# Floor, 1/127 and inverse of the second weight's scales on GpSimd, the int8 product one turn later, and a reordered last phase

## The chip, the cores and the metric

The kernel runs on the 8 cores of one Trainium2 chip. Each core takes one of the 8 batch entries and works alone: the cores exchange nothing. The metric is the device time in microseconds (us) of the slowest core. Before the change it is 277.48 us, the median of 3 runs (276.61 to 277.54).

The engines have short names in the profile: PE is TensorE (PEld its weight loads), DVE is VectorE, ACT is ScalarE, POOL is GpSimd, SP is SyncE, which here issues nearly all DMAs.

## The reference

For one batch entry `x` is 512 x 2048 and everything is float32:

```python
# first layer: a dense product plus a low-rank one, its A chosen by a label
y = x @ weight.T + (x @ lora_A[label]) @ lora_B_w.T * 0.5     # 2048 x 2048 weight, rank 32
# second layer: symmetric int8 quantisation, per row of y and per row of the second weight
def quantise(v):
    scale = clip(max(abs(v), axis=-1), 1e-8, None) / 127
    return clip(round(v / scale), -128, 127), scale
y_int, y_scale = quantise(y)
w2_int, w2_scale = quantise(ffn_weight)                       # 2048 x 2048
out = x + (y_int @ w2_int.T) * y_scale * w2_scale.T
```

Two products of 512 x 2048 x 2048 must be computed, and between them the largest absolute value of every row of `y`. The second weight has to be quantised row by row as well: its largest value per row, the scale (floor 1e-8, times 1/127), the inverse of the scale, and the product with the inverse, rounded to int8.

## The kernel before, in words

**Blocks.** Both weights come in 16 blocks of 128 output rows. A block of the first weight `w` is 128 x 2176 float32 (with its LoRA rows), a block of the second, `w2`, is 128 x 2048, transposed: the 128 rows that need a scale lie along the free axis. The profile shortens names, so that tiles `w_raw` and `w2_raw` both read `w_raw`, `w2_scale` reads `w_scale`, `w2_part` reads `w_part`, `w2_inverse` reads `w_inverse`, `w2_bytes` reads `w_bytes` and `w2_ints` reads `w_ints`.

**First product.** A float32 product is made of 3 products of halves: each block is scaled by a power of two and split into a high and a low f16 part (`w_high` on ACT, L377; `w_low` on DVE, L541). The power comes from the sum of absolute values of the block: ACT sums over the free axis (`w_sum`, L372), POOL takes the largest over the partitions (`w_over_partitions`, L323, one column), DVE makes the power (`w_scales`, L532 to L537). Then PE runs 48 matmuls (`products`, L790 to L792). Blocks 13 to 15 are worked in two halves of 256 columns, so there are 19 units. ACT takes each unit out of PSUM (`take_y`), DVE keeps a running largest value (`y_largest`, L577).

**Second weight beside it.** From block 4 of `w` on, each turn of the loop also handles block j = k - 4 of `w2`. The chain of a block is: DVE largest absolute value over the free axis (`w2_largest`, L582), POOL largest over the partitions (L328, 128 columns), DVE floor and 1/127 (L588), DVE reciprocal (L590), DVE product into int8 (L594), ACT int8 to bf16 (`round_w2`, L394). SP loads the blocks into two slots; block j may be loaded once the int8 product of block j - 2 is done.

**Last phase.** Blocks 12 to 15 of `w2` are handled after the loop. Between them stand the scales of `y` (`half_scales`, `quantise`, `y_to_ints`, each for half of the 512 rows; PE turns the maxima with `turn_tops` and spreads the factors with `spread_factors`) and the 16 output units of 128 x 512 (`out_unit` on PE, 16 matmuls L844; `finish` on DVE, L628 and L633; a store by SP, L298). Units 0 to 7 need blocks 0 to 7 of `w2`, units 8 to 11 need blocks 8 to 11, units 12 to 15 need blocks 12 to 15. Four PSUM banks take the units in turn, so PE may start unit n only when DVE has taken unit n - 4.

**What sets the order.** The program is written engine by engine, in the order in which each is to run; semaphores carry the rest. An engine that waits holds everything written behind it.

On POOL the build puts rows that the kernel's text does not have: the `ISA` rows without operands that carry the line of the instruction behind them (L307 and L323 before the change). In the trace they are the instruction MODIFY_POOL_CONFIG; each names one of two code libraries of GpSimd, number 0 ahead of iota, tensor_scalar and tensor_tensor, number 1 ahead of partition_all_reduce.

## Time and profile before

| what | value |
|---|---|
| median of 3 runs | 277.48 us |
| the profiled execution's own time | 276.66 us |
| its span, on the slowest core (core 5) | 274.9 us |
| PE busy | 250.2 us (91%) |
| DVE busy | 218.9 us (80%) |
| ACT busy | 144.4 us (53%) |
| POOL busy | 32.1 us (12%), 39 instructions |
| one turn of the loop (L594 to L594 on DVE, 76.26 to 86.20) | 9.94 us |
| DMA, mean over the span | 173 GB/s |

The span runs from the first to the last instruction of the core; the execution's own time is 1.8 us longer. Busy time says how long an engine worked, not whether anybody waited for it: for that the idle time and its releaser have to be read, and the order in which the instructions stand.

### The profile page before, as it was taken

Reading aid. Unit: us, or ns where it says so; the run is one execution under the profiler, and the core shown is the slowest. Engines: PE = TensorE matmul, PEld = TensorE weight load, DVE = VectorE, ACT = ScalarE, POOL = GpSimd, SP = SyncE. Lnnn points to the kernel's source line nnn. Section 1 sums busy time; section 2 is a strip of 40 time slices with the busy share of each in tenths; the row PEclk is TensorE's granted clock in tenths of the full one; section 3 lists DMA queues with packets and bytes.
Section 4 is the critical chain, followed back from the end, with each engine's and each line's share of the span. In section 5 each row is a group of like instructions: output and inputs, shape, how many; then the busy total and the mean of one; then the engine's idle time right before and its main releaser. Section 6 shows DMA issues by size and latency. Waiting matters only on the chain.

```text
span 274.9 us, 3210 instructions; the slowest of 8 cores (266.4 to 274.9 us)
## 1 busy us (share of the span) xinstructions
PE 250.2 (91%) x1257; PEld 142.4 (52%) x1257; DVE 218.9 (80%) x251; ACT 144.4 (53%) x150; POOL 32.1 (12%) x39
## 2 busy tenths in 40 slices
PE   0599999999999999999999999777999989599992
PEld 0387778764444444444444448656984434234440
DVE  1464798999999999999999999989899199864442
ACT  2696839467386687678679669443363062200000
POOL 0110000012131311212122131111011000100000
PEclk9999999999999999999999999979999999869998
DMA  6997070792434855855765675044402994042222
GB/s 96 309 320 244 7 289 35 224 306 103 163 141 176 277 196 171 303 173 178 279 212 191 229 241 200 30 153 155 143 12 104 296 355 163 0 152 78 79 76 78
DMA packets 9743, 47.66 MB, mean 173 GB/s; under 512 B 1216, under 2 KB 1216, under 8 KB 5376
## 3 DMA queue, kind: packets, MB, share of 16 engines
q1 hardware_dynamic: 9648, 47.19, 50.8%
q0 software_dynamic: 80, 0.26, 0.3%
q8 instruction: 10, 0.16, 0.2%
q14 instruction: 5, 0.04, 0.1%
HBM read 43.25 MB, written 4.19 MB: 173 GB/s over the span
## 4 chain that ended last, share of the span: by engine, by line
DVE 49%; issue 19%; PE 11%; DMA 8%; ACT 4%; POOL 4%; SPq 3%; POOLq 0%; DVEq 0%
DVE w_part L582 11%; PE bank L844 11%; DVE w_halves L541 11%; DMA w_raw<-w 8%; DVE w_inverse L590 5%; DVE w_bytes L594 4%; POOL w_scale L328 4%; DVE y_tops L577 4%; DVE x_halves L522 3%; DVE x_raw L517 2%; DVE y L618 2%; DVE b_stack L493 2%; ACT x_abs L349 1%; DVE w_scale L588 1%; SPq L261 1%
## 5 line engine op out<-in xcount | busy, mean ns | idle before, releaser
L790 PE MATMUL bank<-x_halves,w_halves 128*128 128x512 f16 (+1 forms) x240 | 81.6, 340 | 4.1 <-DVE w_halves L541 4.1
L791 PE MATMUL bank<-x_halves,w_halves 128*128 128x512 f16 (+1 forms) x240 | 81.5, 339 | 0.0
L792 PE MATMUL bank<-x_halves,w_halves 128*128 128x512 f16 (+1 forms) x240 | 81.4, 339 | 0.0
L844 PE MATMUL bank<-w_ints,y_ints 128*128 128x512 bf16 x256 | 59.0, 393 | 4.0 <-DVE result L628 3.1
L844 PEld LDWEIGHTS bank<-w_ints,y_ints 128*128 128x128 bf16 x256 | 25.5, 101 | 36.3 <-issue 5.2
L394 ACT ACTIVATE w_ints<-w_bytes 128x2048 bf16<-128x2048 int8 x16 | 30.4, 1900 | 25.0 <-DVE w_bytes L594 25.0
L377 ACT ACTIVATE w_halves<-w_raw,w_factor 128x2048 f16<-128x2048 f32 x13 | 26.0, 2001 | 24.8 <-DVE w_factor L537 24.8
L594 DVE TENSOR_TENSOR w_bytes<-w_raw,w_inverse 128x2048 int8<-128x2048 f32 x16 | 36.7, 2292 | 0.6
L582 DVE TENSOR_REDUCE w_part<-w_raw 128x128 f32<-128x2048 f32 x16 | 36.4, 2277 | 0.0
L790 PEld LDWEIGHTS bank<-x_halves,w_halves 128*128 128x128 f16 x240 | 23.7, 99 | 24.3 <-issue 6.9
L792 PEld LDWEIGHTS bank<-x_halves,w_halves 128*128 128x128 f16 x240 | 23.7, 99 | 18.4
L791 PEld LDWEIGHTS bank<-x_halves,w_halves 128*128 128x128 f16 x240 | 23.7, 99 | 17.2
L541 DVE SCALAR_TENSOR_TENSOR w_halves<-w_raw,w_factor,w_halves 128x2048 f16<-128x2048 f32 x13 | 30.5, 2345 | 0.0
L323 POOL PARTITION_ALL_REDUCE w_all<-w_top x13 | 18.2, 1400 | 96.2 <-ACT w_ints L372 53.7
L628 DVE SCALAR_TENSOR_TENSOR result<-bank,y_scale,w_scale 128x512 f32<-128x512 f32 x16 | 12.0, 748 | 15.6 <-PE bank L844 15.6
L372 ACT ACTIVATE w_ints<-w_raw 128x2048 bf16<-128x2048 f32 x11 | 21.0, 1909 | 5.7 <-DMA w_raw<-w 5.7
L328 POOL PARTITION_ALL_REDUCE w_scale<-w_part x16 | 11.4, 711 | 93.8 <-DVE w_part L582 93.8
L730 PE MATMUL bank<-early_high,w_early 128*128 128x512 f32 x32 | 11.0, 463 | 9.8 <-ACT early_high L346 9.7
L633 DVE TENSOR_TENSOR result<-result,x_again 128x512 f32<-128x512 f32 x16 | 11.1, 692 | 6.5 <-DMA x_again<-x 5.9
L590 DVE RECIPROCAL w_inverse<-w_scale 128x128 f32<-128x128 f32 x16 | 15.3, 953 | 0.6
L400 ACT ACTIVATE y_ints<-y 128x1024 bf16<-128x1024 int8 x8 | 8.3, 1055 | 14.0 <-DVE y L618 13.7
L353 ACT ACTIVATE x_halves<-x_raw 128x1024 f16<-128x1024 f32 x8 | 8.4, 1053 | 11.8 <-DVE x_raw L517 11.8
(88 smaller groups left out, 273.1 us busy)
## 6 DMA issues: line engine op xcount, KB each, us to landing
w_raw<-w SPq DMA_DIRECT2D x16, 1024.0 KB, 5.0
w_raw<-w SPq DMA_DIRECT2D x14, 1088.0 KB, 6.3
x_raw<-xt SPq DMA_DIRECT2D x8, 512.0 KB, 11.0
x_again<-x SPq DMA_DIRECT2D x4, 1024.0 KB, 14.1
out<-result SPq DMA_DIRECT2D x16, 256.0 KB, 2.0
w_raw<-w SPq DMA_DIRECT2D x6, 256.0 KB, 8.8
w_raw<-w SPq DMA_DIRECT2D x2, 320.0 KB, 17.4
labels<-label SPq DMA_DIRECT2D x1, 0.5 KB, 8.9
```

Of the source, the lines that this page charges most:

```text
L328: nc.gpsimd.partition_all_reduce(w2_scale[:, j * P:(j + 1) * P], w2_part[:, j % 2, :], P, bass.bass_isa.ReduceOp.max).then_inc(w2_top_read ...
L372: copy(scratch(k), w_block(k).rearrange("p (c n) -> p c n", c=C), ACT.Abs, accum_out=w_top[:, k:k + 1]).then_inc(w_top_ready, 1)
L377: copy(half(k, 0), w_block(k), ACT.Copy, scale=w_factor[:, k:k + 1]).then_inc(w_high_ready, 1)
L394: copy(w2_ints[:, q, :, m * P:(m + 1) * P].rearrange("p (c l) n -> p c l n", l=2), w2_bytes[:, :, :, :].rearrange("p c n l -> p c l n"), A ...
L541: v.scalar_tensor_tensor(out=half(k, 1), in0=w_block(k), scalar=w_factor[:, k:k + 1], in1=half(k, 0), op0=ALU.mult, op1=ALU.subtract).then ...
L582: v.tensor_reduce(w2_part[:, j % 2, :], w2_raw[:, at, :, :, :].rearrange("p c n l -> p n c l"), AX_XY, ALU.max, apply_absolute_value=True) ...
L590: step(v.reciprocal(w2_inverse[:, j % 2, :], scale))
L594: v.tensor_tensor(w2_bytes[:, :, :, :], w2_raw[:, j % RAW_SLOTS, :, :, :], w2_inverse[:, j % 2, :].unsqueeze(1).unsqueeze(3).to_broadcast( ...
L790: mm(bank, wh[:, c, :], x_halves[:, 0, c, cols], start=c == 0, stop=False)
L791: mm(bank, wh[:, c, :], x_halves[:, 1, c, cols], start=False, stop=False)
L792: mm(bank, wl[:, c, :], x_halves[:, 0, c, cols], start=False, stop=False)
L844: last = mm(bank[:, :], y_ints[:, c, t * P:(t + 1) * P], w2_ints[:, q, c, :], start=c == 0, stop=c == C - 1)
```

## The change

It has three parts.

1. After the largest value over the partitions, POOL itself does the floor and the 1/127 (one tensor_scalar on 128 x 128), and then the inverse as a tensor_tensor of the scale and a tile `minus_one` full of -1 with the operation `pow`. DVE loses its tensor_scalar and its reciprocal. The tile `minus_one` is filled once.
2. DVE's int8 product of a block is written one turn later, ahead of the next block's `w2_largest`; ACT's `round_w2` moves with it.
3. The last phase is in another order: the last two turns are written out, `w_scales(15)` stands ahead of `w_low(14)`, `w2` blocks 12 to 15 are interleaved with `quantise` and `finish` in another way, the loads of blocks 14 and 15 stand behind the stores of output units 1 and 3, and `turn_tops` and `spread_factors` stand at other columns of the units.

```diff
+        minus_one = at("minus_one", [P, P], F32, at_w + 15 * K)
...
-            for j in range(NB - LAG, NB):
-                load_w2(j)
+            load_w2(12)
+            load_w2(13)
...
             for n, (q, t) in enumerate(out_units):
+                if n == 2:
+                    load_w2(14)
+                elif n == 4:
+                    load_w2(15)
...
             def w2_over_partitions(j):
                 pool.wait_ge(w2_part_ready, j + 1)
-                nc.gpsimd.partition_all_reduce(w2_scale[:, j * P:(j + 1) * P], w2_part[:, j % 2, :], P,
-                                               bass.bass_isa.ReduceOp.max).then_inc(w2_top_ready, 1)
+                scale = w2_scale[:, j * P:(j + 1) * P]
+                step(nc.gpsimd.partition_all_reduce(scale, w2_part[:, j % 2, :], P, bass.bass_isa.ReduceOp.max))
+                step.settle()
+                step(nc.gpsimd.tensor_scalar(scale, scale, EPS, 1.0 / Q_MAX, ALU.max, ALU.mult))
+                step.settle()
+                if j >= 2:
+                    pool.wait_ge(w2_scaled, j - 1)
+                nc.gpsimd.tensor_tensor(w2_inverse[:, j % 2, :], scale, minus_one[:, :], ALU.pow).then_inc(w2_inverse_ready, 1)
...
+            pool.wait_ge(early_used, EARLY)
+            step(nc.gpsimd.memset(minus_one[:, :], -1.0))
...
             def w2_scales(j):
-                scale = w2_scale[:, j * P:(j + 1) * P]
-                dve.wait_ge(w2_top_ready, j + 1)
-                step(v.tensor_scalar(scale, scale, EPS, 1.0 / Q_MAX, ALU.max, ALU.mult))
-                step.settle()
-                step(v.reciprocal(w2_inverse[:, j % 2, :], scale))
-                step.settle()
+                dve.wait_ge(w2_inverse_ready, j + 1)
...
-            for k in range(LAG, NB):
+            for k in range(LAG, NB - 2):
...
+                if k > LAG:
+                    w2_scales(k - LAG - 1)
                 w2_largest(k - LAG)
-                if k + 1 < NB:
-                    w_scales(k + 1)
-                w2_scales(k - LAG)
+                w_scales(k + 1)
+            w_scales(15)
+            w_low(14)
+            b_low(14)
+            y_largest(11)
+            w_low(15)
+            b_low(15)
+            y_largest(12)
+            w2_scales(9)
+            w2_largest(10)
...
-                products(u, {half_done[0]: {6: lambda: turn_tops(0)}, half_done[0] + 1: {6: lambda: spread_factors(0)}}.get(u))
+                products(u, {half_done[0]: {9: lambda: turn_tops(0)}, half_done[0] + 1: {2: lambda: spread_factors(0)}}.get(u))
...
-                out_unit(n, {0: {12: lambda: turn_tops(1)}, 1: {10: lambda: spread_factors(1)}}.get(n))
+                out_unit(n, {0: {12: lambda: turn_tops(1)}, 1: {5: lambda: spread_factors(1)}}.get(n))
```

**POOL, from the first partition reduction on, before.** `w_all` and `w_top` belong to the first weight, `w_scale` and `w_part` to the second; the bare `ISA` row loads code.

```order
L323 ISA
L323 ISA w_all<-w_top 128x1 [waits w_top_ready] x3
L328 ISA w_scale<-w_part 128x128 [waits w2_part_ready]
L323 ISA w_all<-w_top 128x1 [waits w_top_ready]
L328 ISA w_scale<-w_part 128x128 [waits w2_part_ready]
```

The same place after the change, to the end of block 1 and the beginning of block 2.

```order
L328 ISA
L328 ISA w_all<-w_top 128x1 [waits w_top_ready] x2
L345 MEMSET minus_one 128x128 [waits early_used]
L328 ISA w_all<-w_top 128x1 [waits w_top_ready]
L334 ISA w_scale<-w_part 128x128 [waits w2_part_ready]
L336 ISA
L336 TENSOR_SCALAR w_scale<-w_scale 128x128 [waits pool_step]
L340 TENSOR_TENSOR w_inverse<-w_scale,minus_one 128x128 [waits pool_step]
L328 ISA
L328 ISA w_all<-w_top 128x1 [waits w_top_ready]
L334 ISA w_scale<-w_part 128x128 [waits w2_part_ready]
L336 ISA
```

Before, one bare row stands ahead of all 29 partition reductions. After, a bare row stands ahead of the tensor_scalar of each of the 16 blocks, and another ahead of the next partition reduction, 15 of these: 31 bare rows more.

**DVE, one turn of the loop, before.**

```order
L541 SCALAR_TENSOR_TENSOR w_halves_65<-w_raw,w_factor,w_halves_65 128x2048 [waits w_high_ready]
L493 SCALAR_TENSOR_TENSOR b_stack<-w_raw,w_factor,b_stack 64x128 [waits b_high_ready]
L577 TENSOR_TENSOR y_tops<-abs_ps,y_tops 128x512 [waits y_tops_ready,y_abs_ready]
L582 TENSOR_REDUCE w_part<-w_raw 128x128 [waits w2_loaded0]
L532 TENSOR_SCALAR w_power<-w_all 128x1 [waits w_all_ready]
L535 TENSOR_SCALAR w_unscale<-w_power 128x1 [waits dve_step]
L537 RECIPROCAL w_factor<-w_unscale 128x1 [waits dve_step]
L588 TENSOR_SCALAR w_scale<-w_scale 128x128 [waits w2_top_ready]
L590 RECIPROCAL w_inverse<-w_scale 128x128 [waits dve_step]
L594 TENSOR_TENSOR w_bytes<-w_raw,w_inverse 128x2048 [waits w2_rounded,dve_step]
```

One turn after the change.

```order
L558 SCALAR_TENSOR_TENSOR w_halves_65<-w_raw,w_factor,w_halves_65 128x2048 [waits w_high_ready]
L510 SCALAR_TENSOR_TENSOR b_stack<-w_raw,w_factor,b_stack 64x128 [waits b_high_ready]
L594 TENSOR_TENSOR y_tops<-abs_ps,y_tops 128x512 [waits y_tops_ready,y_abs_ready]
L606 TENSOR_TENSOR w_bytes<-w_raw,w_inverse 128x2048 [waits w2_rounded,w2_inverse_ready]
L599 TENSOR_REDUCE w_part<-w_raw 128x128 [waits w2_loaded0]
L549 TENSOR_SCALAR w_power<-w_all 128x1 [waits w_all_ready]
L552 TENSOR_SCALAR w_unscale<-w_power 128x1 [waits dve_step]
L554 RECIPROCAL w_factor<-w_unscale 128x1 [waits dve_step]
```

Two instructions are gone, and the int8 product (now L606, of the block before) stands ahead of the block's own reduction (now L599), with a wait for POOL's inverse.

**DVE, the last two blocks of the first weight, after the change.** It begins with the power of `w` block 15.

```order
L549 TENSOR_SCALAR w_power<-w_all 128x1 [waits w_all_ready]
L552 TENSOR_SCALAR w_unscale<-w_power 128x1 [waits dve_step]
L554 RECIPROCAL w_factor<-w_unscale 128x1 [waits dve_step]
L558 SCALAR_TENSOR_TENSOR w_halves_67<-w_raw,w_factor,w_halves_67 128x2048 [waits w_high_ready]
L510 SCALAR_TENSOR_TENSOR b_stack<-w_raw,w_factor,b_stack 64x128 [waits b_high_ready]
L594 TENSOR_TENSOR y_tops<-abs_ps,y_tops 128x512 [waits y_tops_ready,y_abs_ready]
L558 SCALAR_TENSOR_TENSOR w_halves_65<-w_raw,w_factor,w_halves_65 128x2048 [waits w_high_ready]
L510 SCALAR_TENSOR_TENSOR b_stack<-w_raw,w_factor,b_stack 64x128 [waits b_high_ready]
L594 TENSOR_TENSOR y_tops<-abs_ps,y_tops 128x512 [waits y_tops_ready,y_abs_ready]
L606 TENSOR_TENSOR w_bytes<-w_raw,w_inverse 128x2048 [waits w2_rounded,w2_inverse_ready]
L599 TENSOR_REDUCE w_part<-w_raw 128x128 [waits w2_loaded0]
```

The last reduction here is that of `w2` block 10, for which POOL waits; six instructions and the int8 product of block 9 now stand between it and the scales of `w` block 15.

## Rows read from the trace of the kernel before

**Rows 1.** Windows, core 5: length, busy time and instructions of each engine, clock, DMA.
```profile
0.00:12.20 12.20, 2.44 (x5) 1.55 (x6) 3.35 (x5) 4.89 (x6) 0.20 (x5) 1.00 0.81 186
66.00:186.00 120.00, 115.93 (x596) 58.91 (x594) 112.39 (x121) 80.58 (x82) 25.13 (x23) 0.99 0.54 190
186.00:275.00 89.00, 78.05 (x428) 42.27 (x426) 60.06 (x73) 20.71 (x21) 2.81 (x4) 0.95 0.37 131
236.00:244.00 8.00, 4.98 (x12) 1.79 (x13) 7.70 (x9) 1.91 (x1) 0.00 (x0) 0.63 0.26 97
```

**Rows 2.** Timeline of one turn on DVE: start, duration, line, shapes, idle before.
```profile
86.20 2.29 DVE L594 TENSOR_TENSOR w_bytes<-w_raw,w_inverse 128x2048 int8<-128x2048 f32 x1
88.41 2.35 DVE L541 SCALAR_TENSOR_TENSOR w_halves<-w_raw,w_factor,w_halves 128x2048 f16<-128x2048 f32 x1
91.17 0.69 DVE L577 TENSOR_TENSOR y_tops<-abs_ps,y_tops 128x512 f32<-128x512 f32 x1
91.77 2.28 DVE L582 TENSOR_REDUCE w_part<-w_raw 128x128 f32<-128x2048 f32 x1
94.89 0.23 DVE L588 TENSOR_SCALAR w_scale<-w_scale 128x128 f32<-128x128 f32 x1 [0.39 <-POOL w_scale L328]
95.15 0.95 DVE L590 RECIPROCAL w_inverse<-w_scale 128x128 f32<-128x128 f32 x1
```

**Rows 3.** Groups by line: count, busy us and mean ns, idle before.
```profile
L590 DVE RECIPROCAL w_inverse<-w_scale 128x128 f32<-128x128 f32 x16 | 15.3, 953 | 0.6
L588 DVE TENSOR_SCALAR w_scale<-w_scale 128x128 f32<-128x128 f32 x16 | 3.6, 226 | 6.5 <-POOL w_scale L328 6.5
```

**Rows 4.** Timeline of POOL around the first turns.
```profile
45.03 0.60 POOL L323 PARTITION_ALL_REDUCE w_all<-w_top  x1 [29.87 <-ACT w_halves L372]
...
66.81 2.26 POOL L323 PARTITION_ALL_REDUCE w_all<-w_top  x1 [7.51 <-ACT w_ints L372]
74.24 0.73 POOL L328 PARTITION_ALL_REDUCE w_scale<-w_part  x1 [5.18 <-DVE w_part L582]
78.91 2.12 POOL L323 PARTITION_ALL_REDUCE w_all<-w_top  x1 [3.94 <-ACT w_ints L372]
84.20 0.71 POOL L328 PARTITION_ALL_REDUCE w_scale<-w_part  x1 [3.17 <-DVE w_part L582]
```

**Rows 5.** The code load at L307: records of the line, core 5.
```profile
L307 POOLq MODIFY_POOL_CONFIG  x2: 11/11/11, 0.8 to 0.8; - x2
```

**Rows 6.** Timeline of POOL at the start, core 5.
```profile
12.19 0.13 POOL L307 IOTA lane<- 128x1 int32 x1 [11.75 <-issue]
12.28 0.19 POOL L308 MEMSET ident<- 128x128 f32 x1
12.63 0.29 POOL L310 TENSOR_SCALAR_AFFINE_SELECT ident<-ident 128x128 f32<-128x128 f32 x1 [0.16 <-POOL ident L308]
13.37 0.19 POOL L316 TENSOR_TENSOR a_row<-a_row,lane 128x1 int32<-128x1 int32 x1
```

**Rows 7.** The same instruction on core 2, where it came latest.
```profile
13.18 0.13 POOL L307 IOTA lane<- 128x1 int32 x1 [12.74 <-issue]
```

**Rows 8.** The second code load, ahead of the first partition reduction, core 5.
```profile
L323 POOLq MODIFY_POOL_CONFIG  x2: 37/37/37, 15.4 to 15.5; - x2
```

**Rows 9.** DMA issues of the page: count, KB each, median us to landing.
```profile
w_raw<-w SPq DMA_DIRECT2D x16, 1024.0 KB, 5.0
x_raw<-xt SPq DMA_DIRECT2D x8, 512.0 KB, 11.0
```

**Rows 10.** Timeline of the end on PE and DVE.
```profile
239.02 30.72 PE L844 MATMUL bank<-w_ints,y_ints 128*128 128x512 bf16 x128 [3.09 <-DVE result L628]
...
245.61 0.75 DVE L628 SCALAR_TENSOR_TENSOR result<-bank,y_scale,w_scale 128x512 f32<-128x512 f32 x1 [1.76 <-PE bank L844]
249.06 0.75 DVE L628 SCALAR_TENSOR_TENSOR result<-bank,y_scale,w_scale 128x512 f32<-128x512 f32 x1 [1.97 <-PE bank L844]
...
270.57 0.69 DVE L633 TENSOR_TENSOR result<-result,x_again 128x512 f32<-128x512 f32 x1
```

**Rows 11.** Timeline of ACT in a turn: the high half, and its wait.
```profile
84.59 2.00 ACT L377 ACTIVATE w_halves<-w_raw,w_factor 128x2048 f16<-128x2048 f32 x1 [2.82 <-DVE w_factor L537]
```

More of the change, by code:

```diff
@@ L699, in _ @@
             y_largest(17)
-            w2_scales(13)
+            w2_largest(12)
             y_largest(18)
-            w2_largest(14)
             half_scales(1)
-            finish(0)
             quantise(2)
             quantise(3)
+            finish(0)
+            w2_scales(12)
+            w2_largest(13)
             finish(1)
             finish(2)
+            w2_scales(13)
+            w2_largest(14)
+            finish(3)
+            finish(4)
             w2_scales(14)
-            finish(3)
             w2_largest(15)
+            finish(5)
+            finish(6)
             w2_scales(15)
-            for n in range(4, len(out_units)):
+            for n in range(7, len(out_units)):
                 finish(n)
```

21 lines of the change are left out of this document (12 added, 9 removed).

## The prediction

> **What bounds the kernel now.** I read the busy time by stretches first [rows 1]. In the loop over the weight blocks (66 to 186 us) PE is busy 115.93 of 120 us and DVE 112.39: a turn takes 9.94 us, set by 48 matmuls, with DVE close behind. In the last phase (186 to 275 us) PE is busy 78.05 of 89 us; it idles 10.95, of which 5.3 lie behind its last matmul (239.02 + 30.72, [rows 10]). Next I read one turn on DVE [rows 2] and the groups by line [rows 3], for what leaves DVE: a floor of 0.23 us and a reciprocal of 0.95 per block. Last I read POOL. It works 25.13 of the 120 us of the loop [rows 1] and looks free; but its timeline [rows 4] and the order of its instructions have to be read together, because the change turns one code load per kernel into two per block.
>
> What a code load costs can be read once. The two records at L307 last 11 ns, at 0.8 us [rows 5]; the iota behind them, which waits for no other engine, begins at 12.19 us on core 5 and at 13.18 on core 2 [rows 6, 7]. So POOL does nothing for 11.4 us (12.19 - 0.8) behind a load, 12.4 on the worst core. The second load of the kernel, at 15.4 us [rows 8], cost nothing, since POOL then waited for the first block until 45.03 [rows 4]. The busy table counts neither.
>
> **The change part by part.**
>
> *DVE's two instructions go.* 16 x (0.23 + 0.95) = 18.9 us [rows 3] and their hand-overs leave DVE. In the loop PE has the longer queue, so this is worth nothing there; in the last phase it can be worth at most what PE idles ahead of its end, 10.95 - 5.3 = 5.7 us.
>
> *POOL's new block.* Per block POOL now does: load library 1; `w_all` of the next first-weight block, 0.60 undisturbed [rows 4]; the 128-column reduction, 0.71 [rows 4]; load library 0; tensor_scalar on 128 x 128, for which the nearest row is the affine select of that shape, 0.29 [rows 6]; pow; and some 0.2 of hand-overs (0.16 stands ahead of the affine select). The order shows 31 loads more than before.
>
> For a load the range is: above, 12.4 us (core 2); below, the start was a busy stretch, in which 512 KB took 11.0 us to land where 1024 KB take 5.0 at the median of the `w2` loads [rows 9], 21.5 against 4.9 ns per KB. Were a load nothing but transfer, it would take 11.4 x 4.9 / 21.5 = 2.6 us in a quiet stretch. I take the row of the operation itself, 11.4.
>
> The Trainium skill (GPSIMD Engine Reference, section 2.1) says that the first call behind a freshly loaded kernel pays about 6 us with no visible instruction. The gap here is of that kind but nearly twice as long [rows 6]; with 5.95 for 11.4 the sum below would be 518 us.
>
> For pow no row exists. Below, a plain pass over 128 x 128, 0.29 us [rows 6]. Above, each of the 128 columns costing a whole one-column tensor_tensor of 0.19 [rows 6]: 24.1 us. A power is a chain of arithmetic per element, so not a plain pass, and it is one instruction, so not 128 of them; on DVE even the division takes 0.95 against 0.23 for the plain op [rows 3]. Neither end has a claim, and I take the middle, 12.2.
>
> The same page (section 3.1) gives about 2.6 cycles per element at 1.2 GHz for a two-input operation on GpSimd, an add. Were pow as cheap, it would be an estimated 0.28 us per block, and the sum 497; no row shows a power, and that case is rival C.
>
> *The period.* 2 x 11.4 + 0.60 + 0.71 + 0.29 + 0.2 + 12.2 = 36.8 us per block, where PE needs 9.94. Does anything else lie in that cycle? When pow of block j - 1 ends, POOL begins to load library 1 (11.4). In that time DVE does the int8 product (2.29) and the reduction of block j (2.28) [rows 2], 4.6 us: hidden. The block of `w` asked for by `w_all` was summed by ACT long before. Behind `w_all`, while library 0 loads, DVE makes the power, ACT the high half (2.0) [rows 11] and DVE the low half (2.35): about 5.5, hidden too. The loads of `w2` land in 5.0 us [rows 9] a period ahead. PE has 9.94 us of work per 36.8. So POOL alone sets the pace, and no other part of the change is on the path while it does: the memset of `minus_one` (0.19, in a wait of 7.51 [rows 4, 6]), ACT's later rounding, the moved columns of `turn_tops` and `spread_factors`, and the two `w2` loads behind stores, which is 5.0 us of landing beside 36. If POOL were quick, their cover would be gone and those 5.0 would be seen twice at most.
>
> *The hand-over at block 10.* POOL needs the reduction of `w2` block 10, which DVE now reaches only behind `w_scales(15)`, and that waits for POOL's `w_all` of the same turn. Behind it stand, by rows 2: power 0.6, low half 2.35 and LoRA rows 0.4, maximum 0.69, the same again (3.4), int8 product 2.29, reduction 2.28: 12 us in which POOL idles, once.
>
> *The sum.* Block 0's partition reduction still starts at 74.24 [rows 4]. Block 0's inverse: 74.24 + 0.73 + 11.4 + 0.5 + 12.2 = 99.1. Fifteen periods: 552.0, less 5 x 0.6 since the last five blocks have no `w_all`, plus 12: block 15's inverse at 660.1. From there: int8 product 2.3; DVE stands at output unit 7, and its taking (0.75) lets PE begin unit 11; five units at 3.45 each (245.61 to 249.06, [rows 10]) are 17.3; finish 1.5; the last store, as before, 3.6 (274.9 - 271.26). That is 25.4, so the span is 685.5. TensorE's granted clock showed 0.63 in the stretch behind a wait of 3.09 us [rows 1, 10]; were all five units at half speed, 17 us would be added, which goes into the range. With the 1.8 us outside the span (276.66 against 274.9) the profiled execution would take **687 us**; that of before is 0.8 under the median of its runs, which changes nothing here.
>
> With s for a load and p for pow the sum is 138.7 + 31 s + 16 p, valid while POOL sets the pace. Its corners: s = 11.4, p = 0.29: 497; s = 12.4, p = 24.1: 909; s = 2.6, p = 24.1: 605.
>
> **The rivals.**
>
> *B, loads shorter in the loop.* In the new loop the queues are nearly quiet (2.1 MB per 36.8 us is 58 GB/s, against 186 at the start [rows 1]). With half of the row, 5.7 us, the time is 138.7 + 177 + 195 = 511. For it: code must come over the same DMA engines. Against it: those engines were busy 0.81 of the start, not all of it, and no row shows a load elsewhere.
>
> *C, pow a plain pass.* Time 497. For it: POOL's other 128 x 128 passes take 0.19 to 0.29 [rows 6]. Against it: GpSimd has no reciprocal row anywhere, and a power by a series is many passes.
>
> *D, not slower.* Loads and pow are both near their lower ends. The cycle on POOL then goes through DVE: int8 product and reduction 4.57, partition reduction 0.71, 0.5, one load, pow. It stays under 9.94 as long as s + p is under 4.2 us; with 2.6 + 0.3 it is 8.7, PE keeps the pace, and the last phase may give up to the 5.7 us: 271 us. From 4.2 on every microsecond of s + p lengthens each of 16 turns. For it: only the quiet-stretch bound. Against it: the 11.4 us on core 5, seen on core 2 as 12.4.
>
> *E, the change does not do what it says:* the load is skipped if the code is still there. But the rows alternate between two libraries, so each finds the other one's code; for this to hold, both would have to fit side by side, and then D's time follows. It is within D's chance.
>
> A POOL instruction can also be held by DVE: the one-column reduction takes 0.60 alone and 2.12 where it starts 0.44 into the low half [rows 2, 4]. In the forecast these DVE passes fall into the loads; at most 2.3 us per block, 37 us, would be added.
>
> **How the numbers follow.** POOL bound with both prices within reach of the values taken (s 9 to 12.4, p 6 to 24): 0.65; B 0.18; C 0.12; D with E 0.03; something between D and a slowdown that can be told, 0.02. The forecast is 687. For the range I leave out the cheapest of B and C, where both prices are low at once (about 0.1), and the corner above 880 (0.05): 490 to 880. A measurement of this kernel tells 0.5% (1.4 us) from no change. Slower by over that: 0.96; within: 0.02; faster: 0.02.
>
> **What would show it.** Right: POOL's timeline has gaps of 8 to 12 us ahead of each tensor_scalar and each reduction behind a pow, put down to no other engine; DVE and PE wait for POOL in every turn; `w_bytes` starts every 37 us or so; PE busy falls under half. The groups by line give pow's mean directly. Wrong: gaps of a few us (B or D); pow under 1 us (C); turns near 10 us (D); or DVE or a DMA named where I name POOL. The single wait at block 10 should be about 12 us on POOL, put down to the reduction of block 10. The tail from the last inverse to the end should be 25 us, up to 43 at the lower clock.

## The result

The changed kernel takes 714.95 us (median of 4 runs, 714.42 to 720.08), the kernel before 277.51 (4 runs, 276.61 to 277.86). The ratio is 2.585, with a 95% interval of 2.576 to 2.593. The profiled execution took 715.05 us itself, with a span of 713.2. The forecast was 687, in a range of 490 to 880: POOL does set the pace and the time fell near the number, but two of the sum's prices were wrong in opposite directions. In one of the ten runs behind 277.77 us below and in one of the six behind 271.57, the cores of one die showed a lower granted clock (about 0.82 to 0.88) and the run took over 309 us: the medians count it, the ratios do not.

### The profile after

The page of the changed kernel: busy time, the chain that ended last, and the groups by line (count, busy us and mean ns, idle time before and its releaser).

```profile
PE 278.2 (39%) x1257; PEld 149.8 (21%) x1257; DVE 201.8 (28%) x219; ACT 144.4 (20%) x150; POOL 366.1 (51%) x72
...
POOL 48%; issue 32%; DVE 8%; DMA 4%; POOLq 3%; PE 3%; SPq 1%; ACT 1%; DVEq 0%
...
L340 POOL TENSOR_TENSOR w_inverse<-w_scale,minus_one 128x128 f32<-128x128 f32 x16 | 333.4, 20835 | 1.3
L817 PE MATMUL bank<-x_halves,w_halves 128*128 128x512 f16 (+1 forms) x240 | 90.6, 377 | 262.8 <-DVE w_halves L558 262.8
L606 DVE TENSOR_TENSOR w_bytes<-w_raw,w_inverse 128x2048 int8<-128x2048 f32 x16 | 36.7, 2292 | 403.0 <-POOL w_inverse L340 403.0
...
L336 POOL TENSOR_SCALAR w_scale<-w_scale 128x128 f32<-128x128 f32 x16 | 11.0, 687 | 147.0 <-issue 147.0
```

The first group is the power: 16 times 20.84 us, 333 us on one engine for 128 x 128 numbers, which DVE's reciprocal made in 0.95 [rows 3]. The last is the floor, and its idle time is worth more than its work: POOL stood 147.0 us ahead of it "issue", for no other engine. A chain that reads POOL 48% and issue 32% says the same in one line: four fifths of the span are the power and something on POOL that the busy table does not count. The int8 product on DVE waited 403.0 us for the inverse.

That something shows in POOL's timeline (start, duration, line, shapes, idle before). Block 0, and the turns of blocks 1, 10 and 12:

```profile
1.09 0.14 POOL L312 IOTA lane<- 128x1 int32 x1 [0.65 <-POOLq L916]
...
74.66 0.73 POOL L334 PARTITION_ALL_REDUCE w_scale<-w_part  x1 [5.18 <-DVE w_part L599]
82.20 0.69 POOL L336 TENSOR_SCALAR w_scale<-w_scale 128x128 f32<-128x128 f32 x1 [6.81 <-issue]
82.97 20.83 POOL L340 TENSOR_TENSOR w_inverse<-w_scale,minus_one 128x128 f32<-128x128 f32 x1
109.81 0.38 POOL L328 PARTITION_ALL_REDUCE w_all<-w_top  x1 [6.01 <-issue]
110.11 0.80 POOL L334 PARTITION_ALL_REDUCE w_scale<-w_part  x1
119.60 0.69 POOL L336 TENSOR_SCALAR w_scale<-w_scale 128x128 f32<-128x128 f32 x1 [8.69 <-issue]
120.37 20.84 POOL L340 TENSOR_TENSOR w_inverse<-w_scale,minus_one 128x128 f32<-128x128 f32 x1
...
461.71 0.73 POOL L334 PARTITION_ALL_REDUCE w_scale<-w_part  x1 [11.79 <-DVE w_part L599]
...
537.08 0.72 POOL L334 PARTITION_ALL_REDUCE w_scale<-w_part  x1 [9.84 <-DVE w_part L599]
551.43 0.69 POOL L336 TENSOR_SCALAR w_scale<-w_scale 128x128 f32<-128x128 f32 x1 [13.63 <-issue]
```

The change between the two libraries stands in every turn. The load of library 1, ahead of a partition maximum, takes 5.8 to 6.0 us wherever POOL waits for nothing else (82.2 us over 14). The load of library 0, ahead of the floor, takes 6.81 to 13.63, 9.19 on average (147.0 / 16). The row of block 0 answers to rows 4, where the same reduction began at 74.24. The first row answers to rows 6 and is a surprise: the iota that began at 12.19 there begins at 1.09 here.

What one turn looks like on DVE, from the inverse of block 0 on (same columns); it answers to rows 2:

```profile
103.84 2.29 DVE L606 TENSOR_TENSOR w_bytes<-w_raw,w_inverse 128x2048 int8<-128x2048 f32 x1 [23.29 <-POOL w_inverse L340]
106.05 2.28 DVE L599 TENSOR_REDUCE w_part<-w_raw 128x128 f32<-128x2048 f32 x1
110.22 0.15 DVE L549 TENSOR_SCALAR w_power<-w_all 128x1 int32<-128x1 int32 x1 [1.90 <-POOL w_all L328]
...
112.83 2.35 DVE L558 SCALAR_TENSOR_TENSOR w_halves<-w_raw,w_factor,w_halves 128x2048 f16<-128x2048 f32 x1 [2.07 <-ACT w_halves L390]
```

DVE's product and reduction lie inside the load of library 1 (103.80 to 109.81) and its low half inside that of library 0 (110.91 to 119.60). The next row of that line stands at 141.24: a turn of 37.40 us, where the loop before had 9.94.

Windows of the changed kernel (length, busy time of PE, PEld, DVE, ACT, POOL, granted clock, DMA share, GB/s): one turn, then a stretch behind PE's idle time, then the long load of library 0 at block 12, beside which x_again (4 MB, issued from 529.96 us on) is loaded.

```profile
97.20:134.60 37.40, 13.31 (x49) 5.42 (x49) 8.36 (x8) 7.25 (x7) 22.62 (x5) 0.64 0.18 58
...
111.00:119.60 8.60, 4.27 (x11) 1.51 (x12) 3.40 (x3) 6.88 (x7) 0.00 (x0) 0.50 0.50 151
538.00:551.40 13.40, 13.40 (x66) 6.41 (x65) 7.01 (x11) 4.23 (x4) 0.00 (x0) 1.00 0.85 264
```

PE works 13.31 of 37.40 us. In the 8.60 us behind its idle time the granted clock is 0.50, that is 1.2 GHz; its work still ends long before POOL's.

### The profile page after: what moved, and what is told of

The parts are those of the page before. It is cut to its first block, busy times and chain, and to the rows that moved or that the text cites. A ratio compares the mean times of both kernels' runs of the same rounds, so it can differ in the third digit from the quotient of the medians.

```text
span 713.2 us, 3287 instructions; the slowest of 8 cores (694.4 to 713.2 us)
## 1 busy us (share of the span) xinstructions
PE 278.2 (39%) x1257; PEld 149.8 (21%) x1257; DVE 201.8 (28%) x219; ACT 144.4 (20%) x150; POOL 366.1 (51%) x72
## 4 chain that ended last, share of the span: by engine, by line
POOL 48%; issue 32%; DVE 8%; DMA 4%; POOLq 3%; PE 3%; SPq 1%; ACT 1%; DVEq 0%
POOL w_inverse L340 44%; POOLq L94 3%; PE bank L871 3%; DMA x_raw<-xt 2%; DVE w_part L599 2%; POOL w_scale L334 2%; POOL w_scale L336 2%; DVE x_halves L539 1%; DMA w_raw<-w 1%; DVE w_halves L558 1%; DVE x_raw L534 1%; SPq L262 1%; SPq L257 1%; POOL w_all L328 1%; DVE y L630 0%
## 5 line engine op out<-in xcount | busy, mean ns | idle before, releaser
L340 POOL TENSOR_TENSOR w_inverse<-w_scale,minus_one 128x128 f32<-128x128 f32 x16 | 333.4, 20835 | 1.3
L817 PE MATMUL bank<-x_halves,w_halves 128*128 128x512 f16 (+1 forms) x240 | 90.6, 377 | 262.8 <-DVE w_halves L558 262.8
L606 DVE TENSOR_TENSOR w_bytes<-w_raw,w_inverse 128x2048 int8<-128x2048 f32 x16 | 36.7, 2292 | 403.0 <-POOL w_inverse L340 403.0
L871 PE MATMUL bank<-w_ints,y_ints 128*128 128x512 bf16 x256 | 65.9, 424 | 131.5 <-DVE result L640 110.3
L818 PE MATMUL bank<-x_halves,w_halves 128*128 128x512 f16 (+1 forms) x240 | 90.1, 375 | 0.0
L819 PE MATMUL bank<-x_halves,w_halves 128*128 128x512 f16 (+1 forms) x240 | 89.4, 372 | 0.0
L336 POOL TENSOR_SCALAR w_scale<-w_scale 128x128 f32<-128x128 f32 x16 | 11.0, 687 | 147.0 <-issue 147.0
L817 PEld LDWEIGHTS bank<-x_halves,w_halves 128*128 128x128 f16 x240 | 25.8, 107 | 288.8 <-issue 273.8
L328 POOL PARTITION_ALL_REDUCE w_all<-w_top x13 | 6.5, 500 | 110.7 <-issue 58.8
L871 PEld LDWEIGHTS bank<-w_ints,y_ints 128*128 128x128 bf16 x256 | 27.0, 107 | 169.3 <-DVE result L640 112.3
L599 DVE TENSOR_REDUCE w_part<-w_raw 128x128 f32<-128x2048 f32 x16 | 36.4, 2277 | 0.0
L558 DVE SCALAR_TENSOR_TENSOR w_halves<-w_raw,w_factor,w_halves 128x2048 f16<-128x2048 f32 x13 | 30.5, 2348 | 18.6 <-ACT w_halves L390 18.6
L819 PEld LDWEIGHTS bank<-x_halves,w_halves 128*128 128x128 f16 x240 | 25.9, 108 | 23.7 <-issue 7.9
L818 PEld LDWEIGHTS bank<-x_halves,w_halves 128*128 128x128 f16 x240 | 25.7, 107 | 21.7 <-issue 6.7
L385 ACT ACTIVATE w_ints<-w_raw 128x2048 bf16<-128x2048 f32 x11 | 21.0, 1908 | 13.4 <-DMA w_raw<-w 13.4
L549 DVE TENSOR_SCALAR w_power<-w_all 128x1 int32<-128x1 int32 x13 | 2.0, 152 | 53.2 <-POOL w_all L328 53.2
L489 DVE TENSOR_TENSOR early_low<-x_raw,early_high 128x1024 fp32r<-128x1024 f32 x8 | 9.8, 1225 | 7.8 <-ACT early_high L359 7.5
## 6 DMA issues: line engine op xcount, KB each, us to landing
x_raw<-xt SPq DMA_DIRECT2D x8, 512.0 KB, 10.4
```

What stands on the lines that cost most here:

```text
L336: step(nc.gpsimd.tensor_scalar(scale, scale, EPS, 1.0 / Q_MAX, ALU.max, ALU.mult))
L340: nc.gpsimd.tensor_tensor(w2_inverse[:, j % 2, :], scale, minus_one[:, :], ALU.pow).then_inc(w2_inverse_ready, 1)
L558: v.scalar_tensor_tensor(out=half(k, 1), in0=w_block(k), scalar=w_factor[:, k:k + 1], in1=half(k, 0), op0=ALU.mult, op1=ALU.subtract).then ...
L599: v.tensor_reduce(w2_part[:, j % 2, :], w2_raw[:, at, :, :, :].rearrange("p c n l -> p n c l"), AX_XY, ALU.max, apply_absolute_value=True) ...
L606: v.tensor_tensor(w2_bytes[:, :, :, :], w2_raw[:, j % RAW_SLOTS, :, :, :], w2_inverse[:, j % 2, :].unsqueeze(1).unsqueeze(3).to_broadcast( ...
L817: mm(bank, wh[:, c, :], x_halves[:, 0, c, cols], start=c == 0, stop=False)
```

## The experiments

Three questions were open. Is it the power and the loads, each at its price? Why was the load's price, read from the row at the start, wrong? And what is the new order worth without them? The diffs are against the changed kernel where nothing else is said.

### The power alone taken away

```diff
-                step(nc.gpsimd.tensor_scalar(scale, scale, EPS, 1.0 / Q_MAX, ALU.max, ALU.mult))
-                step.settle()
-                if j >= 2:
-                    pool.wait_ge(w2_scaled, j - 1)
-                nc.gpsimd.tensor_tensor(w2_inverse[:, j % 2, :], scale, minus_one[:, :], ALU.pow).then_inc(w2_inverse_ready, 1)
+                nc.gpsimd.tensor_scalar(scale, scale, EPS, 1.0 / Q_MAX, ALU.max, ALU.mult).then_inc(w2_inverse_ready, 1)
...
                 dve.wait_ge(w2_inverse_ready, j + 1)
+                step(v.reciprocal(w2_inverse[:, j % 2, :], w2_scale[:, j * P:(j + 1) * P]))
```

> The inverse is VectorE's reciprocal again; partition maximum, floor and 1/127 stay on GpSimd, so all code loads stay (31 more than before). GpSimd alone as the pace: 715 - 16 x 20.84 = 382 us, with the load of library 1 still covering VectorE's 0.95 + 2.29 + 2.28. If it were the loads that are cheap and pow nearly all of it, under 320. If another wait takes over, above 420.

Measured: 391.02 us. The power's 333.4 us are gone and 324 of them came back. Of the other 9, the loads of library 0 account for 7.9 (154.9 us in place of 147.0); the same transfers now stand in turns half as long, which may be why, but no run separates that. Loads alone, at 15.7 us a turn, still hold POOL above the 9.94 of PE, and the kernel stays 41% slower than before.

### A quarter of the columns through the power

```diff
-                nc.gpsimd.tensor_tensor(w2_inverse[:, j % 2, :], scale, minus_one[:, :], ALU.pow).then_inc(w2_inverse_ready, 1)
+                nc.gpsimd.tensor_tensor(w2_inverse[:, j % 2, 0:32], scale[:, 0:32], minus_one[:, 0:32], ALU.pow)
+                nc.gpsimd.tensor_tensor(w2_inverse[:, j % 2, 32:P], scale[:, 32:P], minus_one[:, 32:P], ALU.mult).then_inc(w2_inverse_ready, 1)
```

> pow over 32 of the 128 columns, a plain mult over the other 96 (their inverse is wrong). If a pow costs by the column, it takes 20.84 / 4 = 5.2 us and the kernel 715 - 16 x 15.6 + 16 x 0.3 = 470 us. If it has a large fixed part, nearer 715; the duration of the instruction tells it directly.

The other 96 columns get a product in place of the power, so their inverse is wrong. Measured: 480.79 us. The groups by line of this kernel:

```profile
L340 POOL TENSOR_TENSOR w_inverse<-w_scale,minus_one 128x32 f32<-128x32 f32 x16 | 87.7, 5482 | 1.3
...
L341 POOL TENSOR_TENSOR w_inverse<-w_scale,minus_one 128x96 f32<-128x96 f32 x16 | 6.2, 387 | 0.0
```

From 32 columns to 128 the power grows by 15.35 us, 0.160 us a column with 0.36 fixed. The product of two operands beside it does 96 columns in 0.39. So the cost is the function's, not that of a pass with two operands, and it grows with the columns. The time adds up: 16 x (20.84 - 5.48 - 0.39) = 239.5 us less work, 5.8 us more for the loads of library 0 (152.8), against 234.3 measured.

### The loads alone taken away

```diff
-                step(nc.gpsimd.partition_all_reduce(scale, w2_part[:, j % 2, :], P, bass.bass_isa.ReduceOp.max))
+                step(nc.gpsimd.tensor_scalar(scale, w2_part[:, j % 2, :], EPS, 1.0, ALU.max, ALU.mult))
```

with the same for `w_all`, so that POOL runs from library 0 alone.

> The maximum over the partitions is left out (both partition reductions become a tensor_scalar with the same shapes, so the output is not the reference's); all of GpSimd's code is then in library 0 and no load is left in the loop, pow stays. By simple subtraction of the gaps (16 x 9.2 + 15 x 5.9): 480 us. If the load of library 1 had hidden VectorE's int8 product and reduction (4.57 us per block), these now stand on the path: 4.57 + 0.3 + 0.7 + 21 = 26.6 per block, 536 us.

Measured: 542.79 us, near the second of the two numbers. POOL's timeline of this kernel:

```profile
76.34 20.82 POOL L340 TENSOR_TENSOR w_inverse<-w_scale,minus_one 128x128 f32<-128x128 f32 x1
97.24 2.34 POOL L328 TENSOR_SCALAR w_all<-w_top 128x1 f32<-128x1 f32 x1
101.76 0.65 POOL L334 TENSOR_SCALAR w_scale<-w_part 128x128 f32<-128x128 f32 x1 [2.18 <-DVE w_part L599]
102.49 0.64 POOL L336 TENSOR_SCALAR w_scale<-w_scale 128x128 f32<-128x128 f32 x1
103.21 20.79 POOL L340 TENSOR_TENSOR w_inverse<-w_scale,minus_one 128x128 f32<-128x128 f32 x1
```

In the loop and behind it not one gap of POOL is put down to "issue": the gaps of the changed kernel were the loads. But the turn is 26.87 us (76.34 to 103.21), not the 22.7 that remain when both loads (8.69 and 6.01) are taken off 37.40. DVE's product and reduction, 4.57 us [rows 2], lay under the load of library 1; now POOL waits for them, 2.18 us openly and, by its length, the rest inside the 2.34 of a one-column pass that runs beside DVE's product. What the prediction called hidden was hidden, by the load itself.

### Where the long load at the start came from

The kernel before, with one last piece of work on POOL that needs library 0:

```diff
+        spare = little("spare", [P, 1], F32)
...
             for j in range(NB - LAG, NB):
                 w2_over_partitions(j)
+            step(nc.gpsimd.memset(spare[:, :], 1.0))
+            step.settle()
+            step(nc.gpsimd.tensor_tensor(spare[:, :], spare[:, :], spare[:, :], ALU.add))
+            step.settle()
```

> The kernel before, with one tensor_tensor on a 128x1 tile as GpSimd's last work, so that library 0 is the one left in place when an execution ends. If the 11.4 us at the start was a real load of library 0 because the execution before had left library 1, the iota now starts near 1 us (as in the changed kernel, which also ends on library 0), and the time stays within 1 us of before, since the LoRA rows and the label are waited for anyway. If the 11.4 us was start-up or code fetch of any kind, the iota stays near 12 us.

Measured: 277.85 us (one run, beside a median of 277.0 over 13 runs of the kernel before). POOL's timeline of this kernel:

```profile
1.08 0.14 POOL L308 IOTA lane<- 128x1 int32 x1 [0.65 <-POOLq L894]
...
242.82 0.50 POOL L342 TENSOR_TENSOR spare<-spare 128x1 f32<-128x1 f32 x1 [7.25 <-issue]
```

The iota moved from 12.19 [rows 6] to 1.08 because of a piece of work at the other end of the program. All 14 kernels traced here agree: in the seven that end on library 0 the iota begins at 0.8 to 1.1 us, in the seven that end on library 1 at 12.0 to 13.4. So what a library costs at the start depends on which one the execution before it left. The kernel before ends on library 1 and begins by loading library 0: its 11.4 us were a real load. The changed kernel ends on library 0 and finds it there. The load at the end took 7.25 us, with the DMA engines busy 0.10 of the time where the start had 0.81 [rows 1]. That the traffic makes the difference between 7.25 and 11.4 fits this, but no run took the start's traffic away.

### Smaller transfers: the `w2` blocks, then both weights

```diff
+                few = slice(0, C // 2 if j < RAW_SLOTS else 1)
-                sp.dma_start(w2_raw[:, j % RAW_SLOTS, :, :, :], w2[j]).then_inc(w2_loaded[j % RAW_SLOTS], DMA)
+                sp.dma_start(w2_raw[:, j % RAW_SLOTS, few, :, :], w2[j][:, few, :, :]).then_inc(w2_loaded[j % RAW_SLOTS], DMA)
```

> The changed kernel with only an eighth of each w2 block loaded from block 2 on (the rest of the slot keeps older rows, so the output is not the reference's). GpSimd's loads of library 0 took 6.8 to 13.6 us, 9.2 in the mean, and those of library 1 steadily 5.9. If the difference is traffic (library 0 is loaded while a block of w and one of w2 arrive), the mean for library 0 falls to 7 to 8 us and the kernel to 685 to 697. If library 0 is simply larger, its loads stay at 9 and the kernel at 712 to 716.

Measured: 705.38 us, between the two. POOL's waits of this kernel (who, for whom, us in total, times, longest):

```profile
POOL w_scale L337 <- issue: 119.5, 16, 9.1
POOL w_all L329 <- issue: 75.5, 10, 8.4
```

The loads of library 0 fell from 147.0 us to 119.5, but those of library 1 in the loop rose from 58.8 to 75.5: the block of `w`, issued behind that of `w2`, now lands under the load of library 1 instead (in one turn the DMA engines are busy 0.64 of 182.80 to 188.60 us, and the load ends at 188.65, 8.01 us long). The disturbance moved with the transfer. So the blocks of `w` were cut too:

```diff
+                width = slice(0, (w_raw.shape[2] if k < 6 else 272))
-                sp.dma_start(w_raw[:, k % RAW_SLOTS, :], w[k]).then_inc(w_loaded[k % RAW_SLOTS], DMA)
+                sp.dma_start(w_raw[:, k % RAW_SLOTS, width], w[k][:, width]).then_inc(w_loaded[k % RAW_SLOTS], DMA)
```

> The changed kernel, in which the blocks of the second weight from block 2 on and those of the first from block 6 on are loaded to an eighth only (the rest of each buffer keeps older data); every wait and every instruction stays. Some 0.3 MB move per block instead of 2.1. If the kernel's own transfers are what lengthens a code load, both loads come down to one figure in every turn between block 2 and block 9: with 5.9 us, what the load of library 1 showed in the changed kernel, the 31 loads save 16 x 3.3 = 53 us less what the start and the end keep, and the time is 665 to 675 us. If library 0 takes longer by its size, its load stays at 6.8 us or above beside 5.9 for library 1, and the time is 680 to 690.

Measured: 692.52 us. POOL's waits in this kernel:

```profile
POOL w_scale L338 <- issue: 125.7, 16, 12.6
POOL w_all L330 <- issue: 58.7, 10, 6.0
```

Its timeline, at block 6 and beside x_again:

```profile
287.84 0.38 POOL L330 PARTITION_ALL_REDUCE w_all<-w_top  x1 [5.76 <-issue]
288.13 0.80 POOL L336 PARTITION_ALL_REDUCE w_scale<-w_part  x1
296.12 0.69 POOL L338 TENSOR_SCALAR w_scale<-w_scale 128x128 f32<-128x128 f32 x1 [7.18 <-issue]
...
531.68 0.69 POOL L338 TENSOR_SCALAR w_scale<-w_scale 128x128 f32<-128x128 f32 x1 [12.60 <-issue]
```

Its windows, over the first and the second load of library 0 shown here (the last two columns are the DMA share and GB/s):

```profile
289.00:296.10 7.10, 2.75 (x7) 1.02 (x8) 3.39 (x3) 6.95 (x7) 0.00 (x0) 0.50 0.00 0
519.00:531.60 12.60, 12.60 (x62) 6.01 (x60) 7.05 (x11) 4.23 (x4) 0.08 (x1) 1.00 0.60 194
```

Both causes are there. Transfers this small are over before library 0 is loaded (the DMA engines are busy 0.00 of the first window), and blocks 1 to 9 show 7.20 us for library 0 and 5.9 for library 1, so library 0 takes 1.3 us longer by itself. The same nine turns of the changed kernel show 9.17: the kernel's own weight blocks add 2.0. And beside x_again, which is loaded whole in both, the one at 531.68 still takes 12.60. The loads account for 147.0 - 125.7 = 21.3 of the 22.5 us. The time lies 2.5 us above the interval expected for this case; the loads of blocks 12 to 15, with x_again and the stores beside them, hold 10 us over 7.20 each, and the estimate had left x_again out.

How much a transfer adds does not follow from the DMA share alone. In the kernel with only the `w2` blocks cut, the load beside x_again took 8.64 us with the DMA engines busy 0.94 of the time, here 12.60 with 0.60; over the eight cores the load of block 12 took 9.0 to 13.6 us in the changed kernel and 7.3 to 13.0 in that one. What in the traffic lengthens it stays open.

The Trainium skill ("GPSIMD Engine Reference", section 2.1) puts 5.95 us, without a visible instruction, on the first call behind a freshly loaded kernel. The mean of 5.87 us for library 1 in the changed kernel agrees within 0.1 us. For library 0 the rows decide, 7.20 us in a quiet loop and more beside transfers.

### The order without GpSimd's new work

The floor, the 1/127 and the reciprocal go back to DVE; the late product and the new last phase stay.

```diff
+                nc.gpsimd.partition_all_reduce(scale, w2_part[:, j % 2, :], P, bass.bass_isa.ReduceOp.max).then_inc(w2_inverse_ready, 1)
...
                 dve.wait_ge(w2_inverse_ready, j + 1)
+                scale = w2_scale[:, j * P:(j + 1) * P]
+                step(v.tensor_scalar(scale, scale, EPS, 1.0 / Q_MAX, ALU.max, ALU.mult))
+                step.settle()
+                step(v.reciprocal(w2_inverse[:, j % 2, :], scale))
+                step.settle()
```

> Floor, 1/127 and reciprocal back on VectorE, ahead of the int8 product; the product one turn late and the new last phase stay. If the whole slowdown comes from what GpSimd was given (two code loads and a pow per block), this runs near the kernel before: 271 to 280 us, 274 as the middle, since the last phase can give at most the 5.7 us that TensorE idles ahead of its end. If the late product or the reordered last phase has a price of its own that GpSimd's pace hid, it is above 280.

Measured: 293.4 us (4 runs, 292.71 to 294.25), ratio 1.060 (1.055 to 1.065). Missed: the new order alone costs 16.7 us (293.4 against 276.74 for the kernel before on the same chip). One turn of it on DVE:

```profile
97.96 0.14 DVE L543 TENSOR_SCALAR w_power<-w_all 128x1 int32<-128x1 int32 x1
...
98.32 0.16 DVE L548 RECIPROCAL w_factor<-w_unscale 128x1 f32<-128x1 f32 x1
100.56 2.35 DVE L552 SCALAR_TENSOR_TENSOR w_halves<-w_raw,w_factor,w_halves 128x2048 f16<-128x2048 f32 x1 [2.07 <-ACT w_halves L384]
...
105.17 2.29 DVE L605 TENSOR_TENSOR w_bytes<-w_raw,w_inverse 128x2048 int8<-128x2048 f32 x1
107.38 2.28 DVE L593 TENSOR_REDUCE w_part<-w_raw 128x128 f32<-128x2048 f32 x1
...
112.17 2.35 DVE L552 SCALAR_TENSOR_TENSOR w_halves<-w_raw,w_factor,w_halves 128x2048 f16<-128x2048 f32 x1 [2.07 <-ACT w_halves L384]
```

Each turn has a wait of 2.07 us, 18.6 us in nine turns. ACT cannot begin its high half (2.00, [rows 11]) before `w_factor` is there, and DVE's low half needs the high half. Before, the int8 product stood between the two on DVE and covered ACT. With the product moved ahead, `w_scales(k + 1)` is DVE's last work of the turn and nothing covers it. The turn is 11.62 us instead of 9.94.

The next kernel puts `w_scales(k + 1)` ahead of `w2_largest(k - LAG)` in the loop, against the kernel just shown:

```diff
                     w2_scales(k - LAG - 1)
-                w2_largest(k - LAG)
                 w_scales(k + 1)
+                w2_largest(k - LAG)
```

> The order-only kernel (293.4 us) with the power of the next block, w_scales(k + 1), written ahead of w2_largest instead of behind it. If its slowdown comes from the 2.07 us per turn in which VectorE waits for ScalarE's high half (9 turns, 18.6 us in all), the reduction of 2.28 us now covers it: the turn goes from 11.6 to 9.9 us and the time to 276 to 279. If the turn is long for another reason (w2 slots, DMA, the partition reduction), it stays above 288.

Measured: 282.18 us (281.41 to 283.18), ratio 1.018 (1.013 to 1.022): 11.2 us come back, so the wait for ACT was most of the 16.7. The 276 to 279 expected were missed: the wait for ACT is gone from the trace, but another stands there, DVE for `w_all` 17.7 us in all, 9 times, and over six turns (L605 at 102.68 to 165.18) the turn is 10.4 us, not 9.9. Of the 17.7 us, 8.9 fall in one wait near the end of the loop. So the last two blocks were put back into the loop's order as well:

```diff
-            for k in range(LAG, NB - 2):
+            for k in range(LAG, NB):
...
-            w_scales(15)
-            w_low(14)
...
-            w2_scales(10)
-            w2_largest(11)
```

> As the kernel with w_scales ahead of w2_largest, and the last two blocks of the first weight in the plain order of the loop again (w_scales(15) no longer ahead of w_low(14)). If TensorE's single wait of 13.6 us near 185 us comes from that place, it goes: 8 to 12 us less than the kernel with w_scales moved alone, so 265 to 271 us. If the partition reduction of block 15 was late because of its own DMA, at most 3 us.

Measured: 277.77 us, ratio 1.003 (1.000 to 1.006). 4.4 us come back where 8 to 12 were expected, and it is no faster than the kernel before; why not more stays open. Moving the loads of `w2` blocks 14 and 15 one store earlier came next:

```diff
-                if n == 2:
+                if n == 1:
                     load_w2(14)
-                elif n == 4:
+                elif n == 3:
                     load_w2(15)
```

> As the kernel with plain last blocks, and the loads of w2 blocks 14 and 15 one output store earlier in SyncE's queue. In the order-only kernel VectorE waited 2.41 and 1.47 us for these two loads. If they are on the path, 2 to 4 us less than without; if the end is set by TensorE's output units alone, no change.

Measured: 274.2 us (273.0 to 274.58), ratio 0.988 (0.984 to 0.993). DVE's waits for those two loads (4.1 us in the kernel before it) are gone.

### A version that beats both

The loop of the kernel before, with a last phase in the manner of the change shifted by one block; `w2` block 14 is loaded ahead of x_again and block 15 behind the first store.

```diff
-            for j in range(NB - LAG, NB):
+            for j in range(NB - LAG, NB - 1):
                 load_w2(j)
...
             for n, (q, t) in enumerate(out_units):
+                if n == 1:
+                    load_w2(15)
                 sp.wait_ge(result_ready, n + 1)
...
-            w2_scales(13)
+            w2_largest(13)
             y_largest(18)
-            w2_largest(14)
             half_scales(1)
-            finish(0)
             quantise(2)
             quantise(3)
+            finish(0)
+            w2_scales(13)
+            w2_largest(14)
...
```

> Floor, inverse and int8 product on VectorE in the turn of their own block, as in the kernel before, whose loop runs at TensorE's 9.94 us; the last phase in the manner of the changed kernel (half_scales and quantise ahead of the w2 blocks, two finishes between blocks), and the loads of w2 blocks 14 and 15 ahead of the x loads and behind the first store. If the loop and the last phase are separate terms, it has the loop of before and an end at least as early as the kernel with earlier loads (274.2 us, with a longer loop): 268 to 272. If VectorE's total work in the last phase sets the end, whatever its order, 274 to 277.

Measured: 270.95 us (270.38 to 272.26), ratio 0.979 (0.977 to 0.983). (`turn_tops` and `spread_factors` stand at other columns too.) Its windows answer to rows 1:

```profile
66.00:186.00 120.00, 115.48 (x587) 58.15 (x585) 112.39 (x122) 81.86 (x82) 22.10 (x23) 0.99 0.57 190
...
236.00:244.00 8.00, 8.00 (x39) 3.61 (x37) 7.86 (x10) 1.91 (x1) 0.00 (x0) 1.00 0.29 109
```

The loop is the old one. The window from 236 to 244 showed PE busy 4.98 at a clock of 0.63 before; it is full at 1.00. Is that the order of DVE's instructions, or the place of one transfer? The last kernel is the kernel before with the first two pieces of that diff and nothing else.

> The kernel before, with one transfer moved and nothing else: the load of w2 block 15 is issued behind the first store of the output instead of ahead of x_again. In the kernel before that load waits for the int8 product of block 13 (end at 208.5), and x_again stands behind it in SP's queue (first issue 208.96); the first finish waits 5.9 us for it on DVE (212.96 to 218.90). If that wait is what the new last phase mends, the wait is gone here too and the time falls by 3 to 6 us, to 271 to 274, most of what the early product with a new last phase gained (270.95). If the wait only covered the units' own order, x_again is early, DVE goes on at once, but PE still waits for the int8 products of blocks 14 and 15, and the time stays within 1.4 us of before; then the gain lay in the order of DVE's instructions.

Measured: 271.57 us (median of 6 runs), ratio 0.981 (0.977 to 0.985). One moved transfer brings the whole gain, within what these runs can tell, and the window fills here too:

```profile
236.00:244.00 8.00, 7.54 (x36) 3.25 (x34) 6.94 (x11) 1.91 (x1) 0.00 (x0) 1.00 0.35 133
```

SP's issue of x_again and DVE's timeline of this kernel:

```profile
207.65 3.15 SPq L295 DMA_DIRECT2D x_again<-x  x4
...
213.79 0.74 DVE L630 SCALAR_TENSOR_TENSOR result<-bank,y_scale,w_scale 128x512 f32<-128x512 f32 x1
214.79 0.69 DVE L635 TENSOR_TENSOR result<-result,x_again 128x512 f32<-128x512 f32 x1 [0.26 <-DMA x_again<-x]
```

And the same place in the kernel before:

```profile
208.59 0.33 SPq L273 DMA_DIRECT2D w_raw<-w  x1
208.96 3.38 SPq L295 DMA_DIRECT2D x_again<-x  x4
...
212.22 0.74 DVE L628 SCALAR_TENSOR_TENSOR result<-bank,y_scale,w_scale 128x512 f32<-128x512 f32 x1
218.90 0.69 DVE L633 TENSOR_TENSOR result<-result,x_again 128x512 f32<-128x512 f32 x1 [5.93 <-DMA x_again<-x]
```

The load of block 15 stood ahead of x_again in SP's queue. It waited for the int8 product of block 13 (end at 208.56), and then its megabyte went first. Without it x_again is there at 214.79 instead of 218.90: 1.3 us of the 4.1 come from its earlier issue on SP (207.65 against 208.96), 2.8 because it lands in 7.1 us instead of 9.9. The other 1.6 us of the shorter wait are DVE's, which comes to it that much later in this execution. The change had this move in it; none of its gain could be seen at POOL's pace.

## Why the prediction was right, and where it was wrong

The span comes out as the prediction's own sum with its terms replaced (us, from the two timelines above):

| step | predicted | measured | effect |
|---|---|---|---|
| power, 16 times | 12.2 | 20.84 | +138.2 |
| load of library 0, 16 times | 11.4 | 9.19 | -35.4 |
| load of library 1, 15 times | 11.4 | 5.87 | -83.0 |
| floor and 1/127, 16 times | 0.29 | 0.69 | +6.4 |
| both maxima, hand-overs, start | | | -3.6 |
| hand-over at block 10 | 12 | 11.79 | -0.2 |
| hand-over at block 12, beyond the load | 0 | 4.0 | +4.0 |
| tail | 25.4 | 26.6 | +1.2 |
| sum | | | +27.6 |

687 + 27.6 = 714.6, against 715.05.

**Right: who sets the pace.** POOL bound, every turn, with PE at 39% and DVE waiting for the inverse. The turn of 37.40 us against 36.8 predicted looks like a hit. It is not one: the power was 8.6 us too cheap and the two loads together 7.7 us too dear.

**Wrong: the power.** The term of the sum that failed is the 12.2 us: the power took 20.84. The row taken as a bound from above, a one-column pass for each of 128 columns (24.1), was close in size and the middle of the range was not. The measured 0.160 us a column lies just under the 0.19 of that row, but nothing shows that the two have a cause in common. Against the lower end stood only the argument that a power is a chain of arithmetic; that argument pointed upward, and the value was left in the middle.

**Wrong: the load.** The 11.4 us were a true load of library 0, but a long one, beside the start's traffic; the same load takes 7.2 in a quiet loop, and the other library's 5.9. Rival B had this mechanism, with 5.7 us. With B's load and the measured power, the prediction's own formula gives 138.7 + 177 + 333 = 649; with the loads as they were, 7.6 on average, it gives 707. The case that the forecast rested on asked for a load between 9 and 12.4, and the mean lies outside. The guess about its cause was half right: transfers lengthen a load, but by 2.0 of 9.2 us, not in proportion to the traffic, as the low bound of 2.6 supposed.

**Luck: the number.** The case's own sign, gaps of 8 to 12 us ahead of each floor and each reduction behind a power, held for 12 of the 16 floors and for no reduction (5.8 to 6.0). So the case that was given 0.65 did not come true. That the time fell within 4% of 687 is luck: the two errors nearly cancelled, 138.2 us against 118.4. The wide range owes nothing to that; with either error alone, 825 or 569, the time would still lie inside it.

**Right: what is hidden.** The int8 product, the reduction and both halves lay inside the loads. The kernel without loads shows this from the other side: take the cover away and 4.2 us a turn appear (26.87 against 22.7).

**Right at this pace alone: the order costs nothing.** The prediction said no other part of the change was on the path while POOL set the pace, which held, and for a quick POOL it named only the two late loads, 5.0 us at most twice. The order alone costs 16.7 us. Step by step 11.2 came back with the cover for ACT's high half, 4.4 with the last two blocks and 3.6 with the earlier loads, some 2.5 us more than the 16.7. Rival D's 271 us put nothing on the order. What D would have given with it no run shows: without DVE's 0.23 and 0.95 us the turn of 11.62 would be an estimated 10.4, still above the 9.94 that D counted on.

**The single waits.** Block 10's was forecast at 12 and is 11.79. Block 12's, 9.84, was not seen: its reduction stands behind the int8 product of block 11, two maxima and the first `quantise` steps (4.60 us), so it ends 4.0 us after the load of library 1 (5.87) that would have covered it.

**The clock.** In the loop PE came back from idling at 0.50. In the tail this lasted into the first unit only (0.60 from 690 to 695 us, 1.00 behind it): 26.6 us, with a mean clock of 0.86, and not 43.

## What to carry to other kernels

A busy share of 21% on GpSimd in the loop says nothing about what it costs to give it one more kind of operation: ask first whether that operation is from the same library as its neighbours, and read the gap marked "issue" ahead of the first instruction behind the change. Do not put the middle of two distant ends into a sum as if it were a price: a power of 128 x 128 took 20.84 us where plain passes take under 1, and one run with a quarter of the columns would have told. And when two large unknowns are multiplied by the same count, a time that fits proves neither, so read each term in the trace afterwards. Before work is moved between engines, look at what it covers where it stands, and look at the DMA queue too: here one block's load ahead of x_again cost 5.2 us of 277, which no engine's busy time showed.

## What the runs showed of the hardware that was not expected

- GpSimd keeps a library from one execution to the next. The first instruction that needs one begins at 0.8 to 1.1 us when it is the right one, at 12.0 to 13.4 when it is not (14 traces), and in this kernel neither shows in the time, as POOL then waits for the first block until 45.03 [rows 4].
- The load of library 0 takes 6.7 to 7.6 us in a quiet loop, 9.2 on average beside the weight blocks and mostly more beside x_again (9.0 to 13.6 over the eight cores of the changed kernel).
- The power costs 0.160 us a column of 128 lanes and 0.36 us fixed; the product of two operands, 0.39 us for 96 columns.
- A one-column tensor_scalar on POOL took 2.34 us beside DVE's int8 product (2.29), where one-column work takes 0.13 to 0.19 alone [rows 6]: by its length, the wait for DVE stands inside the duration, as in rows 4.
